# Two of four batches of a gated attention and expert kernel: centred, doubled keys, squares on ScalarE, logits in one read, and idle products in the front

### What is the reference?

```python
kv = k_v @ W_k.T + b_k
out = jnp.einsum('bij,bjd->bid', p, kv)               # p: layer norm of x
sim = jnp.einsum('bid,bjd->bij', out, kv) * scale     # scale = 256 ** -0.5
mu = jnp.mean(sim, axis=-1, keepdims=True)
var = jnp.var(sim, axis=-1, keepdims=True)
sim = (sim - mu) * jax.lax.rsqrt(var + EPS) * ln_gamma + ln_beta
attn = jax.nn.softmax(sim, axis=-1)
...
x = x + jnp.tanh(g_xattn[0]) * attn
x = x + jnp.tanh(g_ffn[0]) * ffn(layernorm(x))        # shared expert and 4 of 16 routed experts
```

### Which lines change?

For batches 0 and 1 the context's negative mean is summed on ScalarE, and a second product adds its projection to the keys in PSUM, so that the keys, and with them each row of similarities, are centred. GpSimd multiplies a copy of the keys by the scaled gamma, and one product of 512 columns gives the centred similarity and the similarity times gamma side by side. ScalarE squares and sums the first half, VectorE makes the variance of it and reads the second half once for the logits. The similarities of these two batches take four banks. The projections of the second half move between the products, and idle products are added behind the key projections, behind the transposes and behind the second pair; those ahead of the first expert product go from six to three.

```diff
@@ -58,7 +58,8 @@
         kv_ps, kvT_ps = bank[4], [bank[5], bank[6], bank[5], bank[5]]
         lnT_ps = [bank[0], bank[1], bank[6], bank[7]]
         qT_ps = [bank[2], bank[3], bank[6], bank[7]]
-        sim_ps = [bank[0], bank[1], bank[6], bank[7]]
+        sim_ps = [bank[0], bank[2], bank[6], bank[7]]
+        pair_ps = bank[0:4]
         hT_ps = [bank[2], bank[3], bank[6], bank[7]]
         logitT_ps, logit_ps = [bank[4], bank[6]], [bank[5], bank[7]]
         first_row_ps = bank[6]
...
@@ -291,8 +296,19 @@
                 if first + 1 < 2 * NF:
                     low_d(k + 1, k + (1 - base), 1 - par)
-            for b in range(B):
-                root(0, b)
+            def keys_gamma(b):
+
+                pool.wait_ge(gamma_ready, 1)
+                pool.wait_ge(kvT_ready, b + 1)
+                nc.gpsimd.tensor_tensor(keys[:, b, 1, :], keys[:, b, 0, :], gamma_scaled[0:CD, :], ALU.mult)\
+                  .then_inc(keys_ready, 1)
+
+            root(0, 0)
+            root(0, 1)
+            keys_gamma(0)
+            keys_gamma(1)
+            root(0, 2)
+            root(0, 3)
             pool.wait_ge(gwhi_ready, 1)
             nc.gpsimd.tensor_tensor(gw_parts[:, :, E:2 * E], gw[:], gw_parts[:, :, 0:E].bitcast(F32), ALU.subtract)\
               .then_inc(gwlo_ready, 1)
@@ -333,7 +349,8 @@
             def kvT_copy(b):
                 act.wait_ge(kvT_done, b + 1)
-                nc.scalar.copy(kvT[:, b * S:(b + 1) * S], kvT_ps[b][0:CD, batch_cols(b)]).then_inc(kvT_ready, 1)
+                dst = keys[:, b, 0, :] if b < 2 else kvT[:, b * S:(b + 1) * S]
+                nc.scalar.copy(dst, kvT_ps[b][0:CD, batch_cols(b)]).then_inc(kvT_ready, 1)
             def kv_copy(h):
                 act.wait_ge(kv_done, h + 1)
@@ -348,6 +365,16 @@
             def q_copy(b):
                 act.wait_ge(qT_done[b], 1)
                 nc.scalar.copy(qT[:, b, :], qT_ps[b][0:CD, 0:S]).then_inc(qT_ready[b], 1)
+
+            def context_mean(b):
+                nc.scalar.activation(logit[0:CD + 1, b, :], cw[:, b * S:(b + 1) * S], ACT.Copy, scale=-1.0 / S,
+                                     accum_out=ctx_neg[:, b:b + 1]).then_inc(ctx_neg_ready, 1)
+
+            def sim_square(b):
+                act.wait_ge(sim_done[b], 1)
+                for t in tiles(b):
+                    nc.scalar.activation(centred[:, t, :], pair_ps[t][:, 0:S], ACT.Square,
+                                         accum_out=sq_sum[:, t:t + 1]).then_inc(sq_ready[b], 1)
             def softmax_exp(b):
                 act.wait_ge(max_ready[b], 1)
@@ -392,6 +419,9 @@
             table_change = {6: lambda: (softmax_exp(2), softmax_exp(3)), 15: lambda: logit_exp(1)}
+            act.wait_ge(ctxw_in, 16)
+            context_mean(0)
+            context_mean(1)
             kv_copy(0)
             kvT_copy(0)
             kvT_copy(1)
@@ -403,17 +433,20 @@
             ln_copy(0)
             ln_copy(1)
             q_copy(0)
+            kv_copy(1)
             high_gu(0, 0, 0, 16, False)
+            sim_square(0)
             q_copy(1)
+            kvT_copy(2)
+            sim_square(1)
             act.wait_ge(shift_ready, 1)
+            act.wait_ge(ctx_neg_ready, 2)
+            softmax_exp(0)
             for t in range(HALF, NT):
                 nc.scalar.activation(ln[:, t, :], xs[:, t, :], ACT.Identity, scale=rstd[:, 0, t:t + 1],
                                      bias=shift[:, t - HALF:t - HALF + 1]).then_inc(ln_ready[t // 2], 1)
-            kv_copy(1)
-            kvT_copy(2)
-            softmax_exp(0)
+            kvT_copy(3)
             ln_copy(2)
-            kvT_copy(3)
             ln_copy(3)
             softmax_exp(1)
             q_copy(2)
@@ -479,6 +512,23 @@
                 for t in tiles(b):
                     nc.vector.scalar_tensor_tensor(centred[:, t, :], sim_of(b, t), meanvar[:, 1, t, 0:1], gamma_scaled[:],
                                                    ALU.subtract, ALU.mult).then_inc(sim_read[b], 1)
+
+            def sim_var(b):
+                dve.wait_ge(sq_ready[b], 2)
+                ts = slice(2 * b, 2 * b + 2)
+                nc.vector.tensor_scalar(var_eps[:, 1, ts], sq_sum[:, ts], SIM_SCALE ** 2 / S, SIM_EPS,
+                                        ALU.mult, ALU.add).then_inc(var_ready, 1)
+
+            def pair_logits(b, n_root):
+
+                dve.wait_ge(rstd_ready, n_root)
+                for t in tiles(b):
+                    ins = nc.vector.scalar_tensor_tensor(logit[:, t, :], pair_ps[t][:, S:2 * S], rstd[:, 1, t:t + 1],
+                                                         beta, ALU.mult, ALU.add)
+                link(ins)
+                ts = slice(2 * b, 2 * b + 2)
+                nc.vector.tensor_reduce(neg_max[:, ts], logit[:, ts, :], AX.X, ALU.max, negate=True)\
+                  .then_inc(max_ready[b], 1)
             def sim_logits(b, n_root):
@@ -635,17 +685,16 @@
             normalise(0, 1, 2, xs, ln, ln_ready)
             x_stats(2)
             x_stats(3)
-            dve.wait_ge(gamma_ready, 1)
-            sim_stats(0)
             dve.wait_ge(rstd_ready, 4)
             nc.vector.scalar_tensor_tensor(shift[:], meanvar[:, 0, HALF:NT, 0], -1.0, rstd[:, 0, HALF:NT],
                                            ALU.mult, ALU.mult).then_inc(shift_ready, 1)
-            sim_centre(0)
-            sim_logits(0, 5)
-            sim_stats(1)
-            sim_centre(1)
-            sim_logits(1, 6)
+            dve.wait_ge(vec_in, 16)
+            dve.wait_ge(gamma_ready, 1)
+            sim_var(0)
+            pair_logits(0, 5)
+            sim_var(1)
+            pair_logits(1, 6)
             dve.wait_ge(gates_ready, 1)
             attention_scale(0)
             residual(0)
@@ -695,6 +744,14 @@
                                             start=True, stop=True)
                 last.then_inc(kv_done, 1)
+            def project_centred(b):
+
+                pe.wait_ge(ctx_neg_ready, b + 1)
+                dst = kvT_ps[b][0:CD, batch_cols(b)]
+                nc.tensor.matmul(dst, wk, cw[:, b * S:(b + 1) * S], start=True, stop=False, skip_group_check=True)
+                nc.tensor.matmul(dst, wk, ctx_neg[:, b:b + 1].to_broadcast([CD + 1, S]), start=False, stop=True,
+                                 skip_group_check=True).then_inc(kvT_done, 1)
+
             def project_transposed(b):
                 nc.tensor.matmul(kvT_ps[b][0:CD, batch_cols(b)], wk, cw[:, b * S:(b + 1) * S], start=True, stop=True)\
                   .then_inc(kvT_done, 1)
@@ -724,8 +781,20 @@
                                             kvT[:, b * S:(b + 1) * S], start=True, stop=True)
                 last.then_inc(sim_done[b], 1)
+            def pair_similarity(b):
+                pe.wait_ge(qT_ready[b], 1)
+                pe.wait_ge(keys_ready, b + 1)
+                pe.wait_ge(lnT_ready[1], 1)
+                for i, t in enumerate(tiles(b)):
+                    last = nc.tensor.matmul(pair_ps[t][:, :], qT[:, b, i * P:(i + 1) * P],
+                                            keys[:, b].rearrange("k r s -> k (r s)"), start=True, stop=True)
+                last.then_inc(sim_done[b], 1)
+
             def hidden(b):
-                pe.wait_ge(sim_read[b], 2)
+                if b < 2:
+                    pe.wait_ge(max_ready[1], 1)
+                else:
+                    pe.wait_ge(sim_read[b], 2)
                 transposes(b, hT_ps, hid, hid_ready, hT_done)
             def route(h):
@@ -832,36 +901,41 @@
                     down(k - 1, 1 - par, int(first - 1 >= NF), first - 1 in (0, NF))
-            def keep_warm(n):
+            def keep_warm(n, spare):
                 for i in range(n):
-                    last = nc.tensor.matmul(bank[5][:, :], zeros[:, 0:P], zeros[:], start=True, stop=True)
+                    last = nc.tensor.matmul(spare[:, :], zeros[:, 0:P], zeros[:], start=True, stop=True)
                 last.then_inc(warm_done, 1)
             pe.wait_ge(zeros_ready, 1)
-            keep_warm(10)
+            keep_warm(10, bank[7])
             pe.wait_ge(ctxw_in, 16)
             project(0)
-            project_transposed(0)
-            project_transposed(1)
+            project_centred(0)
+            project_centred(1)
+            keep_warm(3, bank[7])
             pe.wait_ge(ident_ready, 2)
             transposes(0, lnT_ps, ln, ln_ready, lnT_done)
             transposes(1, lnT_ps, ln, ln_ready, lnT_done)
+            keep_warm(2, bank[7])
             query(0)
-            similarity(0)
-            query(1)
-            similarity(1)
             pe.wait_ge(kv_ready, 1)
             project(1)
+            pair_similarity(0)
+            query(1)
+            pe.wait_ge(kvT_ready, 2)
+            project_transposed(2)
+            pair_similarity(1)
+            keep_warm(4, bank[7])
+            pe.wait_ge(kvT_ready, 3)
+            project_transposed(3)
             for b in (2, 3):
-                pe.wait_ge(kvT_ready, b)
```

(7 more changed lines are left out.)

### What does the profiler show before the change?

How to read it: one execution, slowest core, us unless ns; L and a number is a source line. 1 busy time by engine, 2 the same in 40 slices (tenths; PEclk the granted TensorE clock), 3 DMA queues, 4 the chain that set the end, 5 groups by cost and what they waited for, 6 DMA issues and landing times.

```text
span 201.7 us, 3302 instructions
## 1 busy us (share of the span) xinstructions
PE 184.7 (92%) x994; PEld 151.1 (75%) x994; DVE 139.6 (69%) x291; ACT 98.5 (49%) x197; POOL 96.7 (48%) x101
## 2 busy tenths in 40 slices
PE   7888899969899898988999979899999999999993
PEld 5535558758788686877888767688888888888882
DVE  0759987987888587869756977656566565565654
ACT  2439727233347934352749233555554555545440
POOL 2252252542661565664564344464566545665410
PEclk9879999978999999999999999999999999999998
DMA  6977000002863453441121000132113111132403
GB/s 149 328 230 208 31 3 0 0 0 60 258 213 120 140 131 130 133 131 52 56 96 59 0 0 3 35 106 76 52 57 84 67 52 52 54 88 66 143 13 104
DMA packets 10265, 18.07 MB, mean 90 GB/s; under 512 B 1741, under 2 KB 3789, under 8 KB 10254
## 3 DMA queue, kind: packets, MB, share of 16 engines
q1 hardware_dynamic: 9760, 17.37, 27.5%
q10 hardware_dynamic: 494, 0.57, 1.2%
HBM read 16.82 MB, written 1.11 MB: 89 GB/s over the span
## 4 chain that ended last, share of the span: by engine, by line
PE 48%; DVE 29%; ACT 9%; issue 7%; DMA 3%; POOL 1%; DVEq 0%; SPq 0%; ACTq 0%; POOLq 0%
PE bank L776 28%; PE bank L820 15%; DVE act_f L537 4%; ACT act_hi L388 4%; DVE act_lo L556 4%; DVE weighted L529 3%; DMA xs<-x_in 3%; DVE stats L451 2%; DVE logit L488 2%; PE bank L706 1%; ACT silu_g L377 1%; DVE pick_w L612 1%; POOL rstd L270 1%; DVE ln L463 1%; ACT L377 1%
## 5 line engine op out<-in xcount | busy, mean ns | idle before, releaser
L276 POOL TENSOR_TENSOR w_lo<-w_raw,w_hi 128x256 fp32r<-128x256 f32 (+1 forms) x72 | 85.3, 1197 | 77.7 <-ACT w_hi L319 76.7
L776 PE MATMUL bank<-hT_hi,w_hi 128*128 128x512 f32 x142 | 57.0, 401 | 0.0
L776 PE MATMUL bank<-hT_lo,w_hi 128*128 128x512 f32 x142 | 56.3, 396 | 0.0
L556 DVE TENSOR_TENSOR act_lo<-act_f,act_hi 128x512 fp32r<-128x512 f32 (+1 forms) x37 | 32.0, 867 | 29.2 <-ACT act_hi L388 29.2
L388 ACT CAST act_hi<-act_f 128x512 fp32r<-128x512 f32 (+1 forms) x37 | 22.4, 608 | 53.4 <-DVE act_f L537 45.1
L776 PE MATMUL bank<-hT_hi,w_lo 128*128 128x512 f32 x142 | 44.7, 396 | 0.0
L319 ACT CAST w_hi<-w_raw 128x256 fp32r<-128x256 f32 (+2 forms) x72 | 36.6, 509 | 13.5 <-PE bank L776 13.2
L529 DVE TENSOR_TENSOR weighted<-silu_g,w_row 128x512 f32<-128x512 f32 x30 | 21.9, 730 | 16.1 <-ACT silu_g L377 14.9
L820 PEld LDWEIGHTS bank<-w_hi,act_hi 128*128 128x128 f32 x144 | 21.3, 188 | 13.9 <-issue 11.6
L776 PEld LDWEIGHTS bank<-hT_hi,w_lo 128*128 128x128 f32 x142 | 26.6, 188 | 6.3
L776 PEld LDWEIGHTS bank<-hT_hi,w_hi 128*128 128x128 f32 x142 | 27.1, 191 | 5.1
(11 more groups left out here) (99 smaller groups left out, 139.7 us busy)
## 6 DMA issues: line engine op xcount, KB each, us to landing
w_row<-weight_rows SPq DMA_DIRECT2D x31, 256.0 KB, 3.2
w_raw<-w_in SPq DMA_DIRECT2D x18, 384.0 KB, 3.9
xs<-x_in SPq DMA_DIRECT2D x4, 256.0 KB, 5.8
out<-x SPq DMA_DIRECT2D x4, 256.0 KB, 2.7
cw<-ctxw_in ACTq DMA_DIRECT2D x1, 276.2 KB
vec<-vecs_in ACTq DMA_DIRECT2D x1, 265.0 KB, 5.5
weight_rows<-w_blk SPq DMA_DIRECT2D x4, 16.0 KB
gw<-route_in ACTq DMA_DIRECT2D x1, 16.0 KB, 6.2
```

The lines of the kernel that those rows point to most:

```text
L276: nc.gpsimd.tensor_tensor(w_lo[:, par, cols], w_raw[:, bass.ds(n, 1), cols].rearrange("p o c -> p (o c)"), w_hi[:, par, cols].bitcast(F32) ...
L556: nc.vector.tensor_tensor(act_lo[:, par, toks], act_f[:, par, toks], act_hi[:, par, toks].bitcast(F32), ALU.subtract).then_inc(actlo_done, 1)
L776: last = nc.tensor.matmul(dst, w[:, par, w0 + c * P:w0 + (c + 1) * P], m, start=i == 0, stop=i == len(parts) - 1, skip_group_check=True)
```

### What were the times without the change?

| | before |
|---|---|
| time, median of 3 runs (lowest to highest) | 209.07 us (205.06 to 209.1) |
| time of the profiled execution | 203.61 us |
| its span | 201.7 us |
| TensorE busy | 184.7 us (92%) |
| VectorE busy | 139.6 us (69%) |
| ScalarE busy | 98.5 us (49%) |
| GpSimd busy | 96.7 us (48%) |
| mean granted TensorE clock | 0.979 of full |
| chain that ended last, by engine | PE 48%, DVE 29%, ACT 9%, issue 7%, DMA 3%, POOL 1% |

### Did it help?

| | before | changed |
|---|---|---|
| time, median of 10 runs (lowest to highest) | 208.33 us (203.13 to 209.61) | 208.64 us (207.42 to 210.23) |
| time of the profiled execution | 203.61 us | 206.76 us |
| its span | 201.7 us | 204.6 us |
| TensorE, VectorE, ScalarE busy | 184.7, 139.6, 98.5 us | 188.4, 136.7, 100.7 us |
| mean granted TensorE clock | 0.979 | 0.992 |

The two medians lie so close because six of the ten executions of before were disturbed ones of 208 us and more; the ratio is taken from undisturbed executions of both kernels, and it says slower by 1.5 to 2.7%, or 3.0 to 5.5 us of 204. The two profiled executions differ by 2.9 us of span. The one of the changed kernel, 206.76 us, was the fastest of all its executions, so its trace shows less than the 4.3 us that the ratio stands for.

The account below looks back on a forecast made before the run. It took the kernel, where changed, to be bound by a chain through all engines with VectorE nearly full. The front comes about 3.5 us later, little is taken back: 209.07 + 3 = 212.0 us, range 206.5 to 214.5.

Parts of the forecast that it names:

- the 3 us of the sum: Whole kernel: front about 3.5 us later, little of it taken back behind, counted as 3 us on top of 209.07 us.
- a gain behind it: Behind the front: little of the front's 3.5 us delay is taken back, leaving 3 us.
- VectorE's relief: VectorE in the front: two pairs of statistics (0.76, about 0.3 us) and two centrings (0.87 each) go, about 3.7 us.
- The clock and the added products: TensorE, first query: idle products give back about 1.0 us of 1.97; means and two extra products cost about 1.0 us.
- The wide products: TensorE, similarity products: 1.13 us becomes about 2.2 us per batch; second product ends about 19.3 us, before near 16.6.
- The step that was mis-sized: ScalarE before second exponentials: squares about 1.1 us, two copies of 0.58; exponentials at 25 us, front about 3.5 us later.
- The other side: Pairs run early at full clock, second maximum about 2 us sooner, about 206.5 us; faster by over 2%: chance 0.15.

### Why was the prediction right, and where it was off?

**Direction and size.** I forecast 212.0 us as 209.07 + 3, within 206.5 to 214.5. The median was 208.64 us; the difference came out as 2.9 us of span between the profiled executions and as a ratio of 1.021 (1.0148 to 1.0272), that is 3.0 to 5.5 us, so the 3 us of the sum lie at the lower end. That 212.0 lay 3.4 us above the measured median comes from the time to which I added: 209.07 was the median of three executions, and the one of before whose trace I read took 203.61. That 3 and 2.9 us agree so well is in part luck: I put the front 0.9 us too late and reckoned with a gain behind it that did not come (below). The profiled execution of the changed kernel was its fastest, so the traces account for 2.9 of the 4.3 us that 1.021 stands for; where the rest arises stands in no trace and is open.

**The main cause.** The changed kernel is slower because the front, up to the routing of the first 512 tokens, ends 2.6 us later (routing logits at 34.10 and not 31.47 us), by two terms. Each pair of similarity products is twice as wide and keeps TensorE for 1.98 us, not 1.13. And in ScalarE's queue the squares and the first exponentials now come ahead of the normalisation of batches 2 and 3. So this work of 2.07 us runs at 20.74 us, in front of the second exponentials; in the kernel before it ran at 15.42, while the front waited for VectorE's first centring. In the changed kernel the chain that ended last goes through this work and on through the queries of batches 2 and 3. With products of 256 columns alone (which changes the output) the ratio was 1.0119 and the routing logits came 1.5 us earlier. With that normalisation moved to VectorE alone it was 1.014 in a first run and 1.0072 in a second, and in both the second exponentials followed their maximum by 0.04 us or less. With both edits it was 1.0008 (0.9962 to 1.0054) and the routing logits came at 31.27: with both gone, the loss is gone. That the instructions of ScalarE start in the order in which they were issued is also what the Trainium skill says (PSUM — Partial Sum Buffer, Engine vs sequencer instructions: "ScalarE/VectorE/GpSimdE queues are strict FIFO"); the trace agrees, the exponentials stood ready for 1.44 us.

**VectorE's relief.** I took it that 3.7 us of VectorE's work go, and gave that no share in the front. My own terms add up to 3.9 us (twice 0.76, 0.3 and 0.87); over the whole execution VectorE was busy 2.9 us less. It did shorten a part: from the end of the second product to its maximum it took 3.48 us and not 4.83. ScalarE's queue then took 1.44 us back.

**The clock and the added products.** I reckoned that the idle products give back 1.0 us at the first query and that the context's means and the two extra key products cost as much. The two came out even, but not for the reasons that I gave. The query took 1.08 us and not 1.97, at a granted clock of 1.00, and it ended at 12.60 us where it had ended at 12.44. With the nine added idle products left out it took 1.08 us as well, and it began at 10.47, just as in the kernel before. So the means and the extra key products did not set it behind the kernel before; the idle products ahead of it did, by 1.05 us, and its full clock did not come from them. In that kernel the key products lasted until 9.0 us and TensorE was busy all through 8 to 10 us; in the kernel before they ended at 7.8, TensorE was busy for 1.25 us of these two, and the clock fell to 0.50. Whether the longer key products kept the clock up was not tried by itself. Behind the second pair the idle products did hold it: without them it fell to 0.50, and the ratio stayed at 1.0204.

**The wide products.** I reckoned 2.2 us for each pair of them and the end of the second at 19.3 us; it was 1.98 us, and the end 18.99.

**The step that was mis-sized.** I reckoned the squares at 1.1 us, as long as the exponentials, and the two copies at 1.16 us in full, and so had the second exponentials at 25 us, 5.7 us behind the second product, and the front 3.5 us later. The squares followed each other by 0.37 us, 0.73 for two, the two copies held up the exponentials by 0.95, and the whole stretch from 19.03 to 23.91 was 4.9 us. The second exponentials were 2.4 us later and the front 2.6. I then let 0.5 us be taken back behind the front; nothing was: from the routing logits on, the changed kernel lost another 0.2 to 0.3 us.

**The other side.** The strongest case against was that the second maximum comes 2 us sooner and the kernel gets faster. It came 1.0 us later, 22.47 and not 21.45, because TensorE had no gap left between 9 and 19 us in which the wider products could have hidden.

### What carries over to other kernels?

Work that is taken from a full engine is a gain only if the engine that takes it over has room at that very moment: here TensorE got 1.7 us more in a stretch in which it never waited, and ScalarE got squares ahead of work that had run in its idle time. When an instruction is put into an in-order queue, list what stands behind it and when that was last free to run; the filler that slipped behind it (four normalisations, 2.07 us in all, for which the second exponentials waited 1.44) cost more than the squares themselves (0.73). And an engine that the change frees is the first place to look for room: in the changed kernel VectorE idled from 13.2 to 16.6 us (first line), and moving the four there brought the ratio from 1.021 to 1.0072 (1.014 in another run). ScalarE itself had room too: it waited 1.64 us for the second pair, straight ahead of the second squares (second line). Putting the four back into its own queue there was not tried. Both lines are of the changed kernel's timeline:

```profile
16.56 0.17 DVE L519 TENSOR_SCALAR var_eps<-sq_sum 128x2 f32<-128x2 f32 x1 [3.35 <-ACT centred L376]
...
19.03 0.39 ACT L376 ACTIVATE centred<-bank 128x256 f32<-128x256 f32 x1 [1.64 <-PE bank L789]
```

### What did the runs show of the hardware?

**An idle stretch of 1.8 us cost TensorE its clock.** Without the added idle products, in the one execution that was profiled, it stood still from 18.5 to 20.3 us and was then granted 0.51, 0.50 and 0.50 of its 2.4 GHz in the next three stretches of 2 us, and eight products took 3.68 us where they took 1.94. In the changed kernel, with four idle products in the gap, TensorE stood still there for 0.70 us at a stretch and the clock stayed at 1.00.

**Half rate under a granted clock of 1.00.** In one execution of the kernel with the second half's normalisation on VectorE, products ran at about half rate until some 14 us, although the records show the full clock. Timeline and window of that execution:

```profile
8.54 1.06 PE L751 MATMUL bank<-ctx_neg,cw 65*64 65x256 f32 x2
```

```profile
8.00:10.00 2.00, 2.00 (x6) 1.10 (x5) 1.74 (x6) 0.47 (x2) 0.79 (x1) 1.00 0.87 341
```

The same two instructions took 0.60 us in the other execution of this kernel. Why was not tried.

**VectorE was slowed beside GpSimd.** With products of 256 columns and the second half normalised on VectorE, TensorE was early in the profiled execution, and GpSimd's multiplication of the keys fell on VectorE's normalisation of batch 1:

```profile
9.11 1.62 DVE L493 TENSOR_SCALAR ln<-xs,meanvar,rstd 128x256 f32<-128x256 f32 x2 [0.27 <-POOL rstd L275]
...
9.13 1.46 POOL L303 TENSOR_TENSOR keys<-keys,gamma_scaled 64x256 f32<-64x256 f32 x2
```

Where the two did not meet, in the kernel with the normalisation moved alone, VectorE took 0.73 us for the same and GpSimd 1.42, so it was VectorE that lost. The Trainium skill (SBUF — State Buffer, Who interferes with whom) says that the two share a pair of ports, that a `tensor_scalar` of VectorE can take that pair, and that the loser stands still until the other's instruction ends; the trace agrees in that VectorE's two instructions ended at 10.73 us, just behind GpSimd's two at 10.59. Which of them held the ports when, no row shows.
